# One reciprocal for two score tiles in a causal attention stage

## The diff under test

VectorE issues its reciprocal only at odd tiles, for two neighbouring columns of the sums at once, after the exponential of the odd tile. GpSimd's wait counts pairs: the products of tiles s - 1 and s (s odd) are both released by that one instruction.

```diff
@@ GpSimd, phase A3
                 with pool.Fori(0, B) as b:
                     for s in range(H3):
                         at = slice(0, (s % T + 1) * P)
-                        pool.wait_ge(rec3_ready, b * H3 + s + 1)
+                        pool.wait_ge(rec3_ready, b * (H3 // 2) + s // 2 + 1)
                         nc.gpsimd.tensor_tensor(p3[:, s % 4, at], p3[:, s % 4, at],
                                                 rec3[:, s:s + 1].to_broadcast([P, (s % T + 1) * P]),
                                                 ALU.mult).then_inc(p3_ready, 1)
@@ VectorE, phase A3
                     def over_sum(s):
-                        dve.wait_ge(p3_exp, s0_ + s + 1)
-                        nc.vector.reciprocal(rec3[:, s:s + 1], sum3[:, s:s + 1]).then_inc(rec3_ready, 1)
+                        if s % 2:
+                            dve.wait_ge(p3_exp, s0_ + s + 1)
+                            nc.vector.reciprocal(rec3[:, s - 1:s + 1], sum3[:, s - 1:s + 1]).then_inc(rec3_ready, 1)
```

## What the kernel has to compute

```python
q, k = apply_rotary(q, k, position_ids, l)
ctx = sdpa(q, k, v, causal=True)
# sdpa:
scores = jnp.einsum('bhqd,bhkd->bhqk', q * scale, k)
scores = jnp.where(tril_mask, scores, finfo(float32).min)
p = jax.nn.softmax(scores, axis=-1)
return jnp.einsum('bhqk,bhkd->bhqd', p, v)
# then
ctx = ctx.transpose(0, 2, 1, 3).reshape(b, l, H)
attn_out = jnp.where(vm, ctx @ v_dense, ctx @ l_dense)
hidden_states = residual + attn_out
```

## Where the time went without the edit

| what | before |
|---|---|
| median of 3 runs | 3043.73 us (3034.94 to 3054.26) |
| profiled execution, its time | 3045.11 us |
| profiled execution, its span | 3043.3 us |
| PE (TensorE matmul) busy | 2713.8 us, 89% |
| DVE (VectorE) busy | 1631.8 us, 54% |
| ACT (ScalarE) busy | 810.6 us, 27% |
| POOL (GpSimd) busy | 719.6 us, 24% |
| causal stage, by the first and last start of the reciprocals on L1899 | 1880.0 to 2303.7 us |
| in 1880 to 2304 us: PE, DVE, ACT, POOL busy | 360.03, 321.70, 276.84, 182.89 us |

### Profiler output for the unedited kernel

One profiled execution on the slowest core, in us unless ns is written; L12 is line 12 of the kernel. 1 busy time (PEld: TensorE's weight loads), 2 busy tenths in 40 slices (PEclk: granted clock), 3 DMA queues, 4 the chain that ended last, 5 costly groups with the idle time before them and its releaser, 6 DMA issues.

```text
span 3043.3 us, 39056 instructions
## 1 busy us (share of the span) xinstructions
PE 2713.8 (89%) x12882; PEld 2222.8 (73%) x12883; DVE 1631.8 (54%) x3534; ACT 810.6 (27%) x1720; POOL 719.6 (24%) x840
## 2 busy tenths in 40 slices
PE   6988999989999998999998886888888769999977
PEld 5867777777887777777876675777776557888866
DVE  4577676433347676433245664776777873332221
ACT  3222222111112222111111213764763231111111
POOL 7310000700030002600032005443443445000620
PEclk9988899999999999999999998999999779999989
DMA  6300000300010001200012337332330002000201
GB/s 223 134 18 8 14 14 25 91 14 0 0 45 21 14 13 46 83 1 0 0 55 77 104 104 212 112 92 75 110 92 16 15 14 73 0 0 0 80 25 56
DMA packets 153585, 157.73 MB, mean 52 GB/s; under 512 B 45056, under 2 KB 94848, under 8 KB 153472
## 3 DMA queue, kind: packets, MB, share of 16 engines
q1 hardware_dynamic: 106400, 115.91, 12.8%
q10 hardware_dynamic: 46944, 40.34, 4.1%
q0 software_dynamic: 128, 0.13, 0.0%
HBM read 117.01 MB, written 39.32 MB: 51 GB/s over the span
## 4 chain that ended last, share of the span: by engine, by line
PE 63%; DVE 14%; issue 10%; POOL 7%; ACT 3%; DMA 1%; ACTq 1%; POOLq 0%; DVEq 0%
PE ring L569 13%; PE ring L571 12%; PE ring L570 12%; PE y_psum L569 8%; PE y_psum L570 8%; PE y_psum L571 8%; POOL p L508 6%; PE ring L591 1%; DVE x L1564 1%; DVE pT_lo L1470 1%; DVE pr L1689 1%; DVE qT_lo L1472 1%; DVE oT_lo L1470 1%; DVE sc L1707 1%; DVE sm L1685 1%
## 5 line engine op out<-in xcount | busy, mean ns | idle before, releaser
L476 POOL TENSOR_SCALAR wa_hi<-stage 128x512 fp32r<-128x512 f32 x154 | 98.9, 642 | 1697.1 <-PE ring L571 1206.6
L1804 DVE CAST hT_hi<-hf 128x512 fp32r<-128x512 f32 x128 | 68.1, 532 | 437.8 <-ACT hf L1267 437.8
L569 PE MATMUL ring<-xT_hi,wa_hi 128*128 128x512 f32 x732 | 289.7, 396 | 11.0 <-DVE xT_lo L1657 7.1
L571 PE MATMUL ring<-xT_hi,wa_lo 128*128 128x512 f32 x732 | 287.6, 393 | 0.0
L570 PE MATMUL ring<-xT_lo,wa_hi 128*128 128x512 f32 x732 | 287.1, 392 | 0.0
L508 POOL TENSOR_TENSOR p<-p,rec 128x128 f32<-128x128 f32 (+3 forms) x256 | 183.8, 720 | 244.5 <-DVE rec L1899 242.1
L1267 ACT ACTIVATE hf<-ring 128x512 f32<-128x512 f32 x128 | 76.5, 598 | 590.6 <-PE ring L571 571.1
L478 POOL TENSOR_TENSOR wa_lo<-stage,wa_hi 128x512 fp32r<-128x512 f32 x154 | 204.2, 1326 | 12.9
L569 PEld LDWEIGHTS ring<-xT_hi,wa_hi 128*128 128x128 f32 x732 | 139.0, 190 | 45.6 <-DVE xT_lo L1657 7.4
L1329 ACT ACTIVATE p<-ring,nm 128x128 f32<-128x128 f32 (+3 forms) x256 | 134.8, 527 | 117.1 <-DVE nm L1894 113.7
L571 PEld LDWEIGHTS ring<-xT_hi,wa_lo 128*128 128x128 f32 x732 | 138.7, 189 | 29.8
(11 more groups left out here) (321 smaller groups left out, 7307.1 us busy)
## 6 DMA issues: line engine op xcount, KB each, us to landing
stage<-in_weights SPq DMA_DIRECT2D x228, 256.0 KB, 2.6
q<-scratch_q SPq DMA_DIRECT2D x128, 128.0 KB, 2.7
k<-scratch_k SPq DMA_DIRECT2D x128, 128.0 KB, 2.8
x<-in_x ACTq DMA_DIRECT2D x4, 1024.0 KB, 7.1
scratch_v<-v_out_hi ACTq DMA_DIRECT2D x16, 256.0 KB, 2.1
scratch_v<-v_out_lo ACTq DMA_DIRECT2D x16, 256.0 KB, 2.3
scratch_q<-qk_out_hi ACTq DMA_DIRECT2D x16, 256.0 KB, 2.4
scratch_q<-qk_out_lo ACTq DMA_DIRECT2D x16, 256.0 KB, 2.8
```

What stands on the lines that cost most here:

```text
L476: nc.gpsimd.tensor_scalar(hi, stage[:, n % STAGES, :], 1.0, 1.0, ALU.mult, ALU.mult).then_inc(w_hi, 1)
L569: nc.tensor.matmul(o, l[0], r[0], start=first, stop=False)
L571: return nc.tensor.matmul(o, l[1], r[0], start=False, stop=last)
```

## A guess before measuring

A loop through all engines, from tile 3's reciprocal to the next head's, was taken to bound the stage: 2.98 + 2.94 = 5.92 us, 0.62 more per head, about 40 us over 64 heads, 3044 to 3084 us (3060 to 3102, 8 in 10).

## Timing with the edit

Slower: a run takes 1.8% more time than it did.

| | before | after |
|---|---|---|
| median | 3048.99 us of 4 runs | 3101.53 us of 4 runs (3090.24 to 3112.32) |
| ratio of the times, 95% interval | | 1.0175 [1.0134, 1.0217] |
| first to last maximum of a 512-column tile (64 heads) | 421.9 us | 475.6 us |
| mean distance of these maxima (60 distances inside sequences) | 5.25 us | 6.08 us |
| VectorE (DVE) busy, whole span | 1631.8 us | 1627.7 us |

The kernel became 1.75% slower, about 53 us. The first-to-last row of the table holds all of it: the stage grew by 475.6 - 421.9 = 53.7 us. Of that, 60 x (6.08 - 5.25) = 50 us lie inside the sequences and the rest in the three passages between them.

What follows compares the result with a forecast made beforehand.

Steps and rivals of the forecast that it cites:

- VectorE's saved work: 128 reciprocals of 156 ns removed, 20 us of VectorE; little lies on the loop, so the freed time becomes waiting.
- the pair of tiles 2 and 3: Product of tile 2 starts only with the reciprocal of tile 3; GpSimd then runs 0.83 us and 1.04 us.
- tiles 0 and 1 would fit: Their products are short and VectorE's neighbouring work long, so their shared reciprocal was expected to add nothing.
- the sum: One head: 2.98 us (was 2.36) from reciprocal to copy of tile 3, plus 2.94 of ScalarE: 5.92 us.
- what closed the loop before the change: Reciprocal of tile 3, its product, transposes, copy, then ScalarE without a gap to the next head's reciprocal: 5.30 us.
- the product of tile 3 as a term of the loop: On GpSimd, 1.04 us behind tile 2's 0.83 us, starting 0.9 us later than before, ahead of the transposes.
- the starting point: Period before the change: 5.30 us between the reciprocals of tile 3 of two heads, applied to 64 heads.
- The other side: Loop's waits have more slack than one head shows, the pair fits, VectorE gives back 20 us: 3024 us.

## Looking back

### Why the prediction was right in direction and wrong in its loop

**The main cause.** The kernel is 1.75% slower because GpSimd's products of the even tiles are released one tile later, and the transposes, copies and maxima behind them can't wait that long. With only GpSimd's wait changed, and all 256 one-column reciprocals where they had been, the kernel took 3109.4 us, ratio 1.0194 [1.0136, 1.0253], and 6.05 us per head, against 6.08 with the change and 5.25 before it.

**Right: VectorE's saved work is worth nothing, though it was half of what the prediction took.** The prediction said that the 128 reciprocals saved, some 20 us by their 156 ns, would become waiting, since the late ones had waited for ScalarE already. The kernel with only the wait moved, which keeps all 256, had 473.7 us from the first to the last 512-column maximum; the changed kernel had 475.6. Between these two, with the late release in both, VectorE's busy time in the stage differed by 10.6 us (328.1 against 317.5), not by 20; the recorded 156 ns of a reciprocal overlap the next instruction (last section). The Trainium skill, page "Perfetto Trace Analysis", section "Optimization Strategies", advises to optimize those engines that block the critical path when the matmul engine waits. This case's numbers agree: VectorE was busy for 76% of the stage (321.70 of 424 us), but the reciprocals that were saved stood ahead of a wait of about half a microsecond for ScalarE, and saving them moved nothing.

**Right: the pair of tiles 2 and 3 costs, by way of the product of tile 2.** With only these two tiles sharing a reciprocal the ratio was 1.0107 [1.0052, 1.0163], and a head took 5.77 us, 0.52 more than before. Cutting the product of tile 2 to a third of its columns in the changed kernel (0.83 us to 0.40) took 22 us out of the stage.

**Wrong: that tiles 0 and 1 would fit.** This is the step that failed. The prediction put the cost of the shared reciprocal of tiles 0 and 1 at nothing. That was set down from the length of the product (0.40 us) and of VectorE's neighbouring work, without following the order on VectorE: the shared reciprocal stands behind the next maximum, which stands behind the remainder of tile 2, which itself waits on the late product of tile 2. VectorE's order alone costs too, with the product of tile 2 on time. With only tiles 0 and 1 sharing a reciprocal the kernel took 3069.5 us, ratio 1.0087 [1.0051, 1.0122], and 5.58 us a head: a third of a microsecond per head that the sum had at nought. In the changed kernel ScalarE waits 0.31 us per head for the transpose of tile 0; with that reciprocal put ahead of the maximum the wait went and the stage lost 13.5 of its 53.7 us.

**Wrong: what closed the loop before the change.** The prediction ran it from the reciprocal of tile 3 through GpSimd's product and TensorE's transposes of tile 3 to ScalarE's copy. The copy at 1943.88 came straight behind another instruction of ScalarE, the exponential of the next head's tile 1, which had waited for VectorE's maximum:

```profile
1942.96 0.42 DVE L1894 TENSOR_REDUCE nm<-ring 128x1 f32<-128x256 f32 x1
...
1943.42 0.47 ACT L1329 ACTIVATE p<-ring,nm 128x256 f32<-128x256 f32 x1 [0.56 <-DVE nm L1894]
```

The transposes had ended 0.31 us earlier. So it was in 35 of the 64 heads, those 5.1 to 5.3 us apart; in most of the others the transposes ended just ahead of the copy. In the 35 the loop closed between ScalarE and VectorE, and GpSimd's product had 0.31 us to spare.

**Wrong: the product of tile 3 as a term of the loop.** The sum charged 0.83 + 1.04 us for the products of tiles 2 and 3 in a row. With the product of tile 3 cut to 128 columns nothing came back (ratio 1.0183 [1.012, 1.0246], 6.12 us per head): its transposes start 2.22 us after the reciprocal either way, behind TensorE's own scores and value products. By luck TensorE's order and GpSimd's second product end at nearly the same time (the product at 1944.95 us, the transposes from 1945.10), so this term was almost right in size for a path that didn't close the loop.

**The size.** From the reciprocal of tile 3 to the copy of tile 3 the sum had 2.98 us; it measured 2.88, which is 0.52 more than the 2.36 of before, and 0.52 is what the pair of tiles 2 and 3 costs alone. From there to the next reciprocal it kept the 2.94 us of before; it measured 3.20, and ScalarE's 0.31 us of waiting for tile 0 covers that excess. So 6.08 us came where 5.92 was forecast. The rest is the starting point: one head of 5.30 us was taken for all, while the mean was 5.25, as a few heads of each sequence took 4.9. The growth per head was 0.83 us, not 0.62, and over the stage 53.7 us, not 40; the median time of 3101.5 us lies at the upper edge of 3060 to 3102.

**The other side did not come.** The way to a faster kernel (3024 us) rested on slack in the loop and on 20 us given back by VectorE. The slack of 0.31 us ahead of the copy of tile 3 was real, but counted from the reciprocal of tile 3 the products of tiles 2 and 3 started 1.0 and 0.8 us later than before, and the saved work gave nothing.

### What to carry to other kernels

- Merging two small instructions delays the first result to the time of the second. Price the merge by who waits for the first result, and write down every loop that passes through it, in each engine's program order; a loop may run from one merged pair through another.
- In a pipeline over several engines, test a suspected term by shortening it: a cut of 0.64 us gained nothing and one of 0.43 us gained 22 us, because of where they stood.
- Before merging for an engine's sake, see whether that engine waits a little further on in its order for another one; here it did, and what was saved brought nothing.
- An engine's start may be released by the last of several waits. Before a path is called the loop, see whether its last link stood waiting for it: here the copy stood behind ScalarE's own work, with the transposes already done.

### What the runs showed of the hardware

- A reciprocal of two columns took 165 ns (median), one of one column 154 ns: the length is nearly all fixed cost. The Trainium skill, page "VectorE: DVE Perf Modes", section "The TRN2 errata", says that operations which read SBUF pay a fixed extra cost per instruction. The two medians agree with a cost that is nearly all fixed. But the recorded length is not what an instruction takes from its engine: where nothing held VectorE up, its next instruction started 0.07 to 0.09 us after the start of a reciprocal (1943.41 and 1943.49 us in the kernel before, 2027.63 and 2027.71 us with the reciprocal moved ahead of the maximum). Estimated from that, 128 reciprocals saved are worth about 10 us of VectorE, and 10.6 us were measured.
- GpSimd's product took 0.40, 0.61, 0.83 and 1.04 us for 128, 256, 384 and 512 columns: by these, 1.67 us per thousand columns on top of about 0.19 us.
- Executions of one kernel scatter by 0.7%, along with TensorE's granted clock: the changed kernel took 3112.09 and 3112.32 us at a mean clock of 0.935 and 0.936, and 3090.24 and 3090.98 us at 0.943 and 0.942. The profiled execution of the kernel after was one at 0.935, that of the kernel before had 0.942. This fits the 12.5 us by which the stage begins later: its first product of the probabilities starts at 1880.2 us before and 1892.7 us after. In one stretch of 300 us there, in code that is the same, the clock is 0.95 before:

```profile
900.00:1200.00 300.00, 274.95 (x1366) 227.71 (x1365) 206.68 (x402) 79.99 (x132) 19.43 (x20) 0.95 0.09 24
```

and 0.91 after (columns: the stretch, its length, busy us and count of PE, PEld, DVE, ACT and POOL, granted clock, DMA share, GB/s), and fewer matmuls get done:

```profile
900.00:1200.00 300.00, 278.52 (x1326) 232.21 (x1325) 195.80 (x385) 76.47 (x125) 11.82 (x14) 0.91 0.08 20
```

Why the clock fell in one execution and not in another was not tried.
